# Choosing experts between the chunks of the first shared tiles, in a mixture-of-experts stage

## The diff under test

The steps of the choice leave `route` and run in `experts` as thirteen (`routing`), one in chunk 0 and one in each of the chunks 2 to 13; each stands in VectorE's program behind `half_gate` of its chunk, that is in the first three and a half shared tiles. ScalarE's exponential stands in chunk 1, and the two counting products behind the second tile. GpSimd's scatter waits for `places_done`, and the load of the first routed weights for `owners_done`. The loads of five small tables go from the start of `route` to the start of `experts`. The split of the shared weights goes from the start of `experts` into the last three turns of `route`. Ten shared tiles lead in place of six, and two groups are mixed in place of six. The scratch of the choice lies in the first part of `shared_w`, which is free once it has been split.

```diff
 def route(...)
     all_turns:
         for k in range(2 * pairs, PAIRS):
             turn(k, k % 2)
+            if split:
+                for h in ((0, 1), (2,), (3,))[k - 2 * pairs]:
+                    split(h)
     sync:
         sp.dma_start(gw ...)
-        sp.dma_start(gb ...), (earlier ...), (first_wins ...), (is_token ...), (tile_no ...)
         sp.dma_start(shared_w ...)
     tensor, vector:
-        wait_ge(consts_in, 6 * 16)
+        wait_ge(consts_in, 16)
     vector:
-        one = Steps(dve, m.sem("dve_route"), 100)
...
-        v.tensor_copy(whose[:, :], owner[0:1, :])
 def experts(...)
-    MIXED = 6
+    MIXED = 2
-    LEAD = 6
+    LEAD = 10
     sync:
+        sp.dma_start(gb ...), (first_wins ...), (is_token ...), (tile_no ...), (earlier ...)
...
+        sp.wait_ge(owners_done, 1)
         load_weights(mixed(0)[0])
     gpsimd:
+        pool.wait_ge(places_done, 1)
         for t in range(TOKEN_TILES):
     tensor, def tile(before, t, after):
             up(t, 3, False)
+            if t.shared and isinstance(t.i, int) and t.i == 1:
+                ranks()
     scalar:
         last.then_inc(x3_done, 1)
+        if isinstance(q, int) and q == 1:
+            act.wait_ge(less_max, 1)
+            nc.scalar.activation(scores, scores, ACT.Exp).then_inc(exp_done, 1)
...
         copy(lead(0))
-        for h in range(CH):
-            split(lead(0), h)
         all_tiles(act, tile)
     vector:
+        routing = {0: less_greatest, 2: softmax, 3: greatest, 4: choose_first, 5: greatest, 6: choose_second,
+                   7: shares, 8: count, 9: starts, 10: rows, 11: first_places, 12: second_places, 13: owners}
     vector, def chunk(t, h, splits):
             for of, part in splits:
                 split(of, part)
+            if isinstance(q, int) and q in routing:
+                routing[q]()
             dve.wait_ge(th_done, q + 1)
```

More of the change, by code:

```diff
@@ L783, in _, with route @@
             all_turns(dve, turn)
-def route(nc, H, xn, place, share, whose, shared_w, args):
+def route(nc, H, xn, logits, shared_w, shared_parts, args):
     with ExitStack() as stack:
@@ L796, in route @@
         eps = m.sb("eps", [P, 2])
-        ones = m.sb("ones", [P, P])
-        earlier = m.sb("earlier", [P, P])
         gw = m.sb("gw", [P, 2, E])
[L800 to L803, removed]
         xp = [m.sb(f"xp{b}", [P, 2, D]) for b in range(2)]
@@ L808, in route @@
         rstd = m.sb("rstd", [P, 2])
[L809 to L825, removed]
         ps_xT = m.ps("ps_xT", [P, 2, 2 * P])
         ps_lg = m.ps("ps_lg", [P, 2, E])
-        ps_rank = m.ps("ps_rank", [P, NT, E])
-        ps_total = m.ps("ps_total", [P, NT, E])
         consts_in = m.sem("consts_in")
@@ L841, in route, with quarter, all_turns @@
         lg_copied = m.sem("lg_copied")
[L842 to L845, removed]
+        high_done = m.sem("high_done")
+        low_done = m.sem("low_done")
         shared_w_in = m.sem("shared_w_in")
         PAIRS = NT // 2
+        W13 = 2 * 2 * 2 * I
         def exists(k):
             return not isinstance(k, int) or k < PAIRS
-        def all_turns(engine, turn):
+        def quarter(h):
+            return slice(h * W13 // 4, (h + 1) * W13 // 4)
+        def all_turns(engine, turn, split=None):
             pairs = (PAIRS - 3) // 2
@@ L866, in _ @@
             sp.dma_start(gw[:, :, :], args["gate_wT"].rearrange("(c p) e -> p c e", p=P)).then_inc(consts_in, 16)
[L867 to L871, removed]
             sp.dma_start(shared_w[:, :], args["experts"][E]).then_inc(shared_w_in, 16)
@@ L878, in _ @@
             nc.gpsimd.memset(eps[:, :], EPS).then_inc(consts, 1)
-            nc.gpsimd.memset(ones[:, :], 1.0).then_inc(consts, 1)
-            nc.gpsimd.memset(one_row[:, :], 1.0).then_inc(consts, 1)
             nc.gpsimd.memset(ident[:, :], 0.0).then_inc(consts, 1)
-            pool.wait_ge(consts, 5)
+            pool.wait_ge(consts, 3)
             nc.gpsimd.affine_select(out=ident[:, :], in_=ident[:, :], compare_op=ALU.not_equal, fill=1.0,
@@ L894, in _ @@
             pe.wait_ge(ident_done, 1)
-            pe.wait_ge(consts_in, 6 * 16)
+            pe.wait_ge(consts_in, 16)
             def turn_x(k, b):
@@ L919, in _ @@
             all_turns(pe, turn)
[L921 to L924, removed]
         @block.scalar
@@ L938, in turn, with split @@
                     copy_x(k + 1, 1 - b)
+            def split(h):
+                act.wait_ge(shared_w_in, 16)
+                nc.scalar.activation(shared_parts[0][:, quarter(h)], shared_w[:, quarter(h)], ACT.Copy)\
+                    .then_inc(high_done, 1)
             copy_x(0, 0)
-            all_turns(act, turn)
-            act.wait_ge(less_max, 1)
-            nc.scalar.activation(scores[:, :, :], scores[:, :, :], ACT.Exp).then_inc(exp_done, 1)
+            all_turns(act, turn, split)
         @block.vector
@@ L948, in _ @@
             dve.sem_inc(lg_copied, 1)
-            dve.wait_ge(consts_in, 6 * 16)
+            dve.wait_ge(consts_in, 16)
             def moments(k):
@@ L954, in moments @@
                     last = nc.vector.bn_stats(stats[:, s, :], H[:, bass.ds(2 * k + s, 1), :])
-                stat_steps.then_wait(last, (consts_in, 6 * 16))
+                stat_steps.then_wait(last, (consts_in, 16))
                 for s in range(2):
@@ L975, in turn, with split @@
                 nc.vector.tensor_copy(logits[:, bass.ds(2 * k, 2), :], ps_lg[:, :, :]).then_inc(lg_copied, 1)
+            def split(h):
+                dve.wait_ge(high_done, h + 1)
+                nc.vector.tensor_tensor(shared_parts[1][:, quarter(h)], shared_w[:, quarter(h)],
+                                        shared_parts[0][:, quarter(h)].bitcast(F32), ALU.subtract)\
+                    .then_inc(low_done, 1)
             for k in range(2):
@@ L980, in _ @@
             moments(2)
-            all_turns(dve, turn)
-            one = Steps(dve, m.sem("dve_route"), 100)
[L984 to L1035, removed]
@@ L1036, in _ @@
-            go(v.tensor_reduce(owner[:, :], ended[:, :, :], axis=AX.X, op=ALU.add))
-            go(v.tensor_scalar(owner[:, :], owner[:, :], float(E - 1), None, ALU.min))
-            v.tensor_copy(whose[:, :], owner[0:1, :])
+            all_turns(dve, turn, split)
 class Tile:
@@ L1055, in __init__, with experts @@
         self.blocks = [(0, NB)] if self.classes else [(s * P, P) for s in range(MT // P)]
-        self.split = 0 if self.shared else self.row + 1
-def experts(nc, H, xn, xs, ys, place, share, whose, shared_w, args):
+def experts(nc, H, xn, logits, xs, ys, place, share, whose, shared_w, shared_parts, args):
     SHARED = NT // 2
-    MIXED = 6
+    MIXED = 2
     GROUPS = ROUTED // 2
-    LEAD = 6
+    LEAD = 10
     TRAIL = SHARED - LEAD - MIXED
@@ L1102, in all_tiles @@
         run(mixed(0), lead(LEAD - 1), mixed(1)[0])
-        with engine.Fori(1, MIXED // 2) as q:
-            run(mixed(q), mixed(q - 1)[-1], mixed(q + 1)[0])
+        if MIXED > 2:
+            with engine.Fori(1, MIXED // 2) as q:
+                run(mixed(q), mixed(q - 1)[-1], mixed(q + 1)[0])
         run(plain(MIXED, 3), mixed(MIXED // 2 - 1)[-1], plain(MIXED + 1)[0])
@@ L1125, in experts, with by_token @@
         staged = shared_w[:, 0:W13]
-        parts = [[m.sb(f"{part}{kind}", [P, W13], F32R) for kind in ("routed", "shared")] for part in ("high", "low")]
+        parts = [[m.sb(f"{part}routed", [P, W13], F32R), shared_parts[k]] for k, part in enumerate(("high", "low"))]
+        room = iter(range(0, W13, NT * E))
+        def by_token():
+            at = next(room)
+            return shared_w[:, at:at + NT * E].rearrange("p (t e) -> p t e", e=E)
+        scores, biased, tied, taken, row, tmp = (by_token() for _ in range(6))
+        chosen = [by_token() for _ in range(2)]
+        upto = by_token().rearrange("p t e -> p (t e)").rearrange("p (e t) -> p e t", e=E)
+        ended = shared_w[:, W13 - ROUTED * E:W13].rearrange("p (r e) -> p r e", e=E)
+        ones = m.sb("ones", [P, P])
+        earlier = m.sb("earlier", [P, P])
+        gb = m.sb("gb", [P, E])
+        first_wins = m.sb("first_wins", [P, E])
+        is_token = m.sb("is_token", [P, NT])
+        tile_no = m.sb("tile_no", [P, ROUTED])
+        top = m.sb("top", [P, NT])
+        one_row = m.sb("one_row", [P, NT])
+        tiles_of = m.sb("tiles_of", [P, E])
+        ends = m.sb("ends", [P, E])
+        start = m.sb("start", [P, E])
+        owner = m.sb("owner", [P, ROUTED])
+        placef = m.sb("placef", [P, NT])
         w13 = [[w[:, :].rearrange("p (h c w g i) -> p h c w g i", h=CH, c=2, w=2, g=2) for w in part]
@@ L1145, in experts @@
         ps_y = m.ps("ps_y", [P, 2, D])
+        ps_rank = m.ps("ps_rank", [P, NT, E])
+        ps_total = m.ps("ps_total", [P, NT, E])
+        consts_in = m.sem("consts_in")
+        consts = m.sem("consts")
+        less_max = m.sem("less_max")
+        exp_done = m.sem("exp_done")
+        taken_done = m.sem("taken_done")
```

(102 more changed lines are left out.)

## The computation

```python
scores = softmax(xt @ gate_w.T)             # 8 experts
_, idx = top_k(scores + gate_b, 2)
weights = take_along_axis(scores, idx)
comb = (weights[..., None] * one_hot(idx, 8)).sum(1)

def body(acc, p):                           # once for each expert
    ew1, eb1, ew3, eb3, ew2, eb2, ce = p
    h = swiglu((xt @ ew1 + eb1) * (xt @ ew3 + eb3))
    return acc + ce[:, None] * (h @ ew2 + eb2), None
routed, _ = scan(body, zeros_like(xt), (w1, b1, w3, b3, w2, b2, comb.T))
shared = swiglu((xt @ sw1 + sb1) * (xt @ sw3 + sb3)) @ sw2 + sb2
return routed + shared
```

## The kernel as it stood

| what | before |
|---|---|
| time, median of 3 runs | 2406.76 us (2405.14 to 2411.92) |
| the profiled execution's own time | 2403.32 us |
| span of its trace | 2401.6 us |
| TensorE busy | 2074.5 us (86%) |
| VectorE busy | 1839.9 us (77%) |
| ScalarE busy | 1028.5 us (43%) |
| GpSimd busy | 895.8 us (37%) |

### Profiler output for the unedited kernel

How to read it: one execution, slowest core, us unless ns; L and a number is a source line. 1 busy time by engine, 2 the same in 40 slices (tenths; PEclk the granted TensorE clock), 3 DMA queues, 4 the chain that set the end, 5 groups by cost and what they waited for, 6 DMA issues and landing times. The chain is left out here.

```text
span 2401.6 us, 42241 instructions
## 1 busy us (share of the span) xinstructions
PE 2074.5 (86%) x13616; PEld 1726.7 (72%) x13616; DVE 1839.9 (77%) x4164; ACT 1028.5 (43%) x1843; POOL 895.8 (37%) x1213
## 2 busy tenths in 40 slices
PE   6985888987659999999999999977979999956776
PEld 4653776766559999999999999976756666634443
DVE  4873999999367888889999998777845565637997
ACT  1111333332223555555556655311134454426776
POOL 1455999996337100000000000364454344304554
PEclk9996999999559999999999999978969999978998
DMA  2114000000122445447777776230000000010000
GB/s 62 53 44 188 0 0 0 0 0 1 46 73 104 129 141 157 142 126 204 210 215 212 211 212 196 59 92 14 1 2 3 2 2 1 2 58 9 20 21 21
DMA packets 81779, 182.02 MB, mean 76 GB/s; under 512 B 11598, under 2 KB 48527, under 8 KB 80288
## 3 DMA queue, kind: packets, MB, share of 16 engines
q1 hardware_dynamic: 64544, 153.62, 21.1%
q0 software_dynamic: 6272, 16.85, 2.2%
q10 hardware_dynamic: 10880, 10.49, 1.3%
HBM read 147.02 MB, written 33.64 MB: 75 GB/s over the span
## 5 line engine op out<-in xcount | busy, mean ns | idle before, releaser
L1258 PE MATMUL ex_ps_up<-ex_xThigh,ex_highrouted 128*128 128x256 f32 x1280 | 366.4, 286 | 0.5
L1258 PE MATMUL ex_ps_up<-ex_xThigh,ex_lowrouted 128*128 128x256 f32 x1280 | 360.2, 281 | 0.0
L1258 PE MATMUL ex_ps_up<-ex_xTlow,ex_highrouted 128*128 128x256 f32 x1280 | 360.0, 281 | 0.0
L1229 POOL DMA_INDIRECT xn<-ys_dram,place x66 | 65.2, 988 | 761.0 <-DMA ys_dram<-ex_yrow 741.2
L1258 PEld LDWEIGHTS ex_ps_up<-ex_xThigh,ex_highrouted 128*128 128x128 f32 x1280 | 240.9, 188 | 7.6 <-issue 7.6
L1258 PEld LDWEIGHTS ex_ps_up<-ex_xTlow,ex_highrouted 128*128 128x128 f32 x1280 | 241.1, 188 | 0.0
L1258 PEld LDWEIGHTS ex_ps_up<-ex_xThigh,ex_lowrouted 128*128 128x128 f32 x1280 | 240.9, 188 | 0.0
L1315 ACT ACTIVATE ex_th<-ex_glc 128x256 f32<-128x256 f32 (+1 forms) x228 | 94.4, 414 | 267.5 <-DVE ex_glc L1374 267.5
L2059 DVE CUSTOM_DVE_ANT_0 at_ps_s<-at_ps_s,at_later_key 128x258 f32<-128x258 f32 (+1 forms) x512 | 168.5, 387 | 42.3 <-PE at_ps_s L1901 41.2
L1354 DVE TENSOR_TENSOR ex_lowrouted<-shared_w,ex_highrouted 128x1024 fp32r<-128x1024 f32 x160 | 194.8, 1217 | 0.0
L519 POOL TENSOR_TENSOR rec_nrm<-rec_ss,rec_half 128x65 f32<-128x65 f32 x16 | 172.7, 10792 | 15.0 <-DVE rec_ss L703 15.0
(11 more groups left out here) (303 smaller groups left out, 5375.5 us busy)
## 6 DMA issues: line engine op xcount, KB each, us to landing
shared_w<-experts_dram SPq DMA_DIRECT2D x160, 512.0 KB, 3.9
ex_wt<-experts_dram SPq DMA_DIRECT2D x40, 520.0 KB, 3.8
xs_dram<-rec_zero_rows SPq DMA_DIRECT2D x10, 1024.0 KB, 12.2
ex_xrow<-xs_dram SPq DMA_DIRECT2D x40, 256.0 KB, 3.4
ys_dram<-ex_yrow ACTq DMA_DIRECT2D x40, 256.0 KB, 4.2
ex_b<-experts_b_dram SPq DMA_DIRECT2D x41, 128.0 KB, 3.5
tok_xa<-tok_x_dram SPq DMA_DIRECT2D x16, 260.0 KB
tok_xr<-tok_xr_dram SPq DMA_DIRECT2D x16, 256.0 KB, 2.7
```

What stands on the lines that cost most here:

```text
L1229: pool.indirect_dma_start(out=routed[0:n, t % RING, k, :], out_offset=None, in_=ys, in_offset=bass.IndirectOffsetOnAxis(ap=place[k][0:n, t ...
L1258: last = nc.tensor.matmul(ps_up[h % 2][:, w, k, 0:t.cols], w13[part][t.kind][:, h, c, w, k, :], xT[x_part][t.b][:, c, 0:t.cols], start=c = ...
```

## Expected

The prediction took the changed stretch as bound first by a chain on VectorE alone, then by TensorE. Its terms, 21 + 4 - 5.5, save some 20 us, giving 2387 us, with 2380 to 2396 as the range.

## Timing with the edit

Run time went down by 1.0%.

| what | before | after |
|---|---|---|
| time, median of 4 runs each | 2405.95 us (2405.14 to 2411.92) | 2382.38 us (2379.39 to 2384.66) |
| the profiled execution's own time | 2403.32 us | 2381.77 us |
| span of its trace | 2401.6 us | 2380.0 us |
| TensorE busy | 2074.5 us | 2076.4 us |
| VectorE busy | 1839.9 us | 1838.5 us |

The changed kernel takes 0.990 of the time of before (95% interval 0.9881 to 0.9920), 23.6 us less by the medians. Every engine works as long as before, within 2 us; the work has moved.

A forecast was written before the change was run, and what follows sets the result against it.

The forecast's parts named there:

- TensorE starts on the shared tiles 21 us earlier: Between the last router scores and first shared product: the choice's 21.6 us leave the chain; first product 21 us earlier.
- Five small loads off the router's head: 4 us: At the router's start, VectorE waited until 625.5 for the last small load; five loads leave, saving an estimated 4 us.
- What the choice costs among the chunks: 5.5 us: First shared tiles: 4 us for choice work that doesn't fit, 1 to 2 for counting products and TensorE's wait.
- The order of the leading and mixed tiles counts nothing: Shared tiles: more leading and fewer mixed ones move work within a stretch TensorE fills either way; nothing counted.
- The way to a slower kernel, TensorE's clock at half: First shared tiles: TensorE, waiting on late VectorE, gets half clock; 51 us more, not 5.5; about 2433 us; slower 0.03.

## Looking back

### Why the prediction was right

The main cause of the 23.6 us is that the choice of experts left the chain between the last router scores and the first shared product: that stretch went from 26.95 to 5.88 us, and with the choice alone put back it was 26.70 us, the stage 17.65 us longer and the kernel at 2396.49 us, 14.1 more than the changed kernel by the medians. The second cause is the start of the router, 5.8 us earlier. Together these are 23.5 of the 24.9 us by which the stage became shorter in the traces. Most of the rest, 1.2 us, lies behind the first product in the kernel with the choice put back too; the kernel before with ten leading tiles alone is 1.3 us shorter there, too little to tell from nothing. The forecast of 2387 us was 4.6 us above the 2382.38 measured: its sum was 21 + 4 - 5.5, and the traces have 21.1 + 5.8 - 2.0, or 24.9.

*TensorE starts on the shared tiles 21 us earlier.* Right: 21.1 us. The terms were the choice's own 21.6 us, the first quarter of the split (1.2 us) that no longer stands ahead of the first product, and 1.2 us for the last quarter, now behind the last scores; they add up to 21.6 and not 21, so that the forecast meets the tenth is luck. With the choice put back and the splits left in the router the stretch took 26.70 us, against 26.95 before, so the two quarters nearly cancel. What is missing from 21.6 agrees with the wait for the bias load, which the terms leave out: 3.8 us in the changed kernel, 3.1 before.

*Five small loads off the router's head: 4 us.* Right in kind, too small: 5.8 us. VectorE began 7.50 us behind the stage's first instruction with them and 1.69 without, and with only these loads put back at the head, 7.55. The load of the gate weights is issued first in either kernel; what changed is that VectorE's first instruction waits for it alone and not for all six, and with it alone VectorE started 1.7 us after its issue. The five issues are 0.47 us apart, 2.4 us in all, but the last of them also landed late: 5.1 us from its issue to VectorE's start (620.34 to 625.46). The Trainium skill, in "DMA: Bandwidth & Descriptors", section "Anatomy of one DMA — SWDGE (gpsimd) path", gives a transfer there some 2 us of fixed cost beside its bytes; these loads go by SyncE's queue, for which no run here tests that figure, and the single load's 1.7 us is near it and the last one's 5.1 is not. The same table of 20 KB, loaded at the start of `experts` in the changed kernel, landed 2.7 us after its issue. Which part of the 5.1 us is due to the 64 KB table ahead of it, to the 2568 KB of shared weights issued right behind it, or to the many short pieces wasn't tried.

*What the choice costs among the chunks: 5.5 us.* Right in kind, too large: 4.2 us over the first four tiles and 3.2 us at the end of the stage, by the trace with the choice alone put back. The prediction reckoned with 18 to 19 us of work in 15 us of gaps (its 51 us of TensorE time are 53 by its own figures, three and a half tiles of 116 products at 153 in 20 us, which changes little). VectorE did become nearly full there (9.4 to 9.5 of 10 us in three of the four windows from 700 to 740 us), but TensorE, which has two PSUM buffers to run ahead in, waited for a free one only 1.2 us in all. The largest loss is in one place: 2.2 us of waiting for the marks that the counting products read, and 1.2 us for those products.

*The order of the leading and mixed tiles counts nothing.* Right as the worth of that part alone: ten leading tiles in the kernel before took 1.0007 of its time. The prediction didn't say what they are for. With six of them in the changed kernel TensorE stood 56.3 us for the scatter of the tokens, which waits for the choice, and the kernel took 2449.26 us.

*The way to a slower kernel, TensorE's clock at half.* Didn't come: the granted clock was 1.00, the 2.4 GHz level, from 690 us to the end of the routed tiles, even in the 10 us in which TensorE was busy only 7.84. The clock does fall where TensorE waits longer: with six leading tiles in the changed kernel, where TensorE was busy 4.3 of 60 us, the granted clock of that stretch was 0.57.

The Trainium skill, in "Perfetto Trace Analysis", section "Optimization Strategy", says that where the most contended engine changes over time "performance may be improved by interleaving those regimes". The traces agree: a stretch in which VectorE worked alone was laid into one that TensorE filled, and the stage became 24.9 us shorter with every engine as busy as before.

### What to carry to other kernels

Here a serial stretch on one engine was worth its length less some 4 us, because the next stage left that engine gaps; the price is read from the gaps' sum and, more so, from the points at which the full engine must wait for a result of the moved work (here 2.2 of some 4 us in one wait). Before moving such work later, follow who needs its result: here a scatter of 85 us hangs behind the choice, and four more tiles of independent work ahead of its reader kept 56 us of waiting away. The first instructions of a stage should not wait for loads that they don't need, however small: one shared wait for five tables of 109 KB together cost 5.8 us, though the load that was needed had been issued first.

### What the runs showed of the hardware

Small loads on one queue landed later here than their issue suggests: six of them, issued within 2.8 us, held VectorE, which waited for all of them, for 7.5 us, a single one for 1.7 us. The last of the six came 5.1 us after its issue; the same load, at another place in the changed kernel, landed after 2.7.

The granted clock of the attention stage differs from execution to execution of kernels that don't differ there (0.81 to 0.87 of full over the same 190 us in the six traces), and the execution with the lowest clock took longest behind the stage (790.9 us, the others 779.2 to 783.8). This may be why medians of some ten runs here carry a few us that no edit explains; it is why stretches of the traces settled the terms.

TensorE's pace at full clock wasn't quite the same in two kernels that give it the same products. In these windows of 400 us of routed tiles it was full in both the changed kernel (first) and the one with the small loads put back at the router's head (second), at the same clock, and yet the trace has 2992 products in the first and 2973 in the second:

```profile
1000.00:1400.00 400.00, 399.16 (x2992) 382.74 (x2991) 361.36 (x773) 237.91 (x438) 0.00 (x0) 1.00 0.71 212
```

```profile
1000.00:1400.00 400.00, 400.00 (x2973) 384.45 (x2973) 361.19 (x773) 238.07 (x438) 0.00 (x0) 1.00 0.71 211
```

A trace can miss a few records, but the distance from tile to tile shows it too: 15.53 us in the first and 15.59 in the second, tile after tile, which over the 40 routed tiles is most of the 2.3 us by which the second was longer behind its first product (919.22 against 916.91 us). The later leading tiles were likewise some 15.1 us apart in the three kernels that choose among the chunks and 15.3 us in the three that don't. Each is read from one execution of each kernel, and neither is explained.
